# Final norm, scores and shared expert of an early-fusion model with tokens on partitions, the residual added in the eviction, and the normed rows stored by the norm

**Trace summary.** How to read it: one execution, slowest core, us unless ns; L and a number is a source line. 1 busy time by engine, 2 the same in 40 slices (tenths; PEclk the granted TensorE clock), 3 DMA queues, 4 the chain that set the end, 5 groups by cost and what they waited for, 6 DMA issues and landing times. The chain is left out here.

```text
span 13541.9 us, 201184 instructions
## 1 busy us (share of the span) xinstructions
PE 11900.2 (88%) x53560; PEld 6601.2 (49%) x53560; DVE 12672.3 (94%) x7562; ACT 11185.8 (83%) x23486; POOL 12133.6 (90%) x3795
## 2 busy tenths in 40 slices
PE   7888888888888888888888888888888888888899
PEld 5444444444444444444444444444444444444776
DVE  4999999999999999999999999999999999999543
ACT  4888888888888888888888888888888888888311
POOL 3999999999999999999999999999999999999034
PEclk8999999999999999999999999999999999999889
DMA  4555555555555555555555555555555555555123
GB/s 130 161 165 162 165 162 161 167 161 170 165 166 162 163 162 162 167 160 167 162 167 166 165 165 161 166 159 166 161 166 161 162 168 163 169 164 157 48 58 72
DMA packets 794394, 2099.99 MB, mean 155 GB/s; under 512 B 97604, under 2 KB 382340, under 8 KB 791552
## 3 DMA queue, kind: packets, MB, share of 16 engines
q1 hardware_dynamic: 697072, 1688.67, 35.6%
q0 software_dynamic: 95808, 403.86, 15.2%
q10 hardware_dynamic: 720, 0.55, 0.0%
HBM read 1419.25 MB, written 288.23 MB: 126 GB/s over the span
## 5 line engine op out<-in xcount | busy, mean ns | idle before, releaser
L990 POOL TENSOR_TENSOR dbu<-dtu_rep,b_rep 128x1944 f32<-128x1944 f32 x2056 | 9132.4, 4510 | 148.5 <-DMA dtu_rep<-dtu_rows 101.6
L925 DVE TENSOR_TENSOR_SCAN h<-ps,dbu 128x972 f32<-128x972 f32 x4109 | 8707.3, 2165 | 178.1 <-ACT ps L701 159.2
L701 ACT ACTIVATE ps<-dt_rep,A_cur 128x323 f32<-128x323 f32 x12327 | 5906.1, 522 | 901.2 <-DVE h L925 808.8
L519 PE MATMUL ps<-h,fold 128*32 128x486 f32 x16408 | 3454.8, 588 | 130.4 <-POOL h L999 119.6
L933 DVE TENSOR_TENSOR h<-h,ps 128x1944 f32<-128x1944 f32 (+2 forms) x2052 | 3455.9, 1695 | 3.0 <-PE ps L506 3.0
L999 POOL TENSOR_TENSOR h<-h,c_rep 128x972 f32<-128x972 f32 (+1 forms) x769 | 2239.6, 2975 | 8.4 <-DVE h L925 4.8
L603 PE MATMUL ps<-u_raw,w_cv 128*128 128x162 f32 (+7 forms) x8256 | 1802.2, 371 | 19.1 <-ACT terms L745 10.5
L603 PEld LDWEIGHTS ps<-u_raw,w_cv 128*128 128x128 f32 x8256 | 1360.0, 190 | 491.9 <-ACT terms L745 149.3
L519 PEld LDWEIGHTS ps<-h,fold 128*32 128x32 f32 x16408 | 754.2, 110 | 1628.7 <-issue 1345.2
L590 PE MATMUL ps<-x_norm,w_u 96*128 96x324 f32 (+1 forms) x4144 | 995.4, 384 | 243.0 <-ACT x_R L732 178.5
L506 PE MATMUL ps<-xp_rows,sel_c 16*128 16x324 f32 x2052 | 830.1, 484 | 332.1 <-DVE h L933 320.9
(11 more groups left out here) (189 smaller groups left out, 11608.0 us busy)
## 6 DMA issues: line engine op xcount, KB each, us to landing
dt_rep<-dt_rows SPq DMA_DIRECT2D x1028, 486.0 KB, 6.4
dtu_rep<-dtu_rows SPq DMA_DIRECT2D x1028, 486.0 KB, 6.0
sums<-terms POOLq DMA_DIRECT2D x258, 972.0 KB, 6.7
b_rep<-b_rows SPq DMA_DIRECT2D x1029, 162.0 KB, 5.8
sums<-sums POOLq DMA_DIRECT2D x258, 486.0 KB, 4.5
dtu_rows<-terms SPq DMA_DIRECT2D x258, 486.0 KB, 2.8
dt_rows<-sums SPq DMA_DIRECT2D x257, 486.0 KB, 3.5
c_rep<-b_rows SPq DMA_DIRECT2D x771, 162.0 KB, 2.8
```

The source lines that it names most:

```text
L519: mm = pe.matmul(y_ps[32 * r:32 * r + 32, half, :], fold[:, :], flat(h, step)[:, half * YW:(half + 1) * YW], start=(s < NR), stop=(s == la ...
L701: ins = act.activation(decay[s % 2][:, it * L + 1:(it + 1) * L], dt_rep[:, s % NR, it, 1:L], ACT.Exp, scale=A_cur[:, it * N + s:it * N + s ...
L925: dve.tensor_tensor_scan(flat(h, s), decay[s % 2], flat(dbu, s), 0.0, ALU.mult, ALU.add).then_inc(s_scan, 1)
L990: pool.tensor_tensor(steps(dbu, s, 2), steps(dtu_rep, r, 2), each(b_rep[:, q, :], 2), ALU.mult).then_inc(s_dbu, 1)
```

**Old kernel.**

| what | value |
|---|---|
| median of 3 runs | 13,553.63 us (13,551.23 to 13,554.96) |
| the profiled execution | 13,543.7 us, span 13,541.9 us |
| busy in the span | VectorE 94%, GpSimd 90%, TensorE 88%, ScalarE 83% |
| mean granted TensorE clock | 0.965 of full speed |
| embedding and first norm | 0 to about 152 us |
| scan layers | about 152 to 12,517 us |
| final norm and scores | about 12,517 to 12,657 us; TensorE clock 0.50 to 1.00 by stretches of 10 us |
| shared expert and search | about 12,657 to 12,848 us; 12,680 to 12,840 us at clock 1.00, TensorE busy 40.0 of each 40 us, VectorE 20.0 to 23.9 |
| placing, then the experts | to 12,930 us, then to the end |

**Reference program.**

```python
h = tok(x, W, b)                                   # 16 images, 196 patches each, to 192 channels
h = concatenate([h, txt], axis=1)                  # 16 x 324 tokens x 192, all float32
h = h + mamba_16_layers(layernorm(h))              # ends with rmsnorm(out, final_norm_w)
n = layernorm(h)
scores = sigmoid(n @ gate_weight.T)                # 5184 tokens x 16 experts
topk_score, topk_ids = top_k(scores.T, 648)        # each expert takes 648 tokens
y = scatter_add(expert_ffn(n[topk_ids]) * topk_score)
shared = (silu(n @ Ws_g.T) * (n @ Ws_u.T)) @ Ws_d.T
return h + y + shared
```

**Patch.** The embedding keeps the residual with tokens on partitions: ScalarE copies it from PSUM into `h_tok`, which is stored in a new layout of `h_rows`. The final norm works on `x_R` in place: VectorE scales, GpSimd adds the residual, VectorE measures with bn_stats and normalises into `n_tok`, which is stored in `n_rows` right there; TensorE then turns it into `nrm` by ScalarE's evictions. The orders of ScalarE and VectorE run over three iterations for one group. In the shared expert the products with the doubled identity and the transposes go, and one VectorE operation with `x_R` as its second input evicts and adds the residual. The diff is cut;

```diff
-                kept = h_rows.rearrange("p (c t) -> p c t", c=2)
-
-                def store(i):
-                    at = slice(2 * (i - N_EDGE) * L, 2 * (i - N_EDGE + 1) * L)
-                    sp.wait_ge(s_ev, 2 * (i + 1))
-                    sp.dma_start(kept[:, :, at], x_T[:, :, at]).then_inc(s_st, 16)
+                def store(b):
+                    sp.wait_ge(s_kept, b + 1)
+                    sp.dma_start(h_rows[:, b * ROW:(b + 1) * ROW], h_tok[b % 2][:, :, :].rearrange("p c d -> p (c d)")
+                                 ).then_inc(s_st[b % 2], 16)
...
                 def root(b):
                     act.wait_ge(s_mom, b + 1)
                     wait(act, s_nrm, b - 1)
+                    wait(act, s_st[b % 2], 16 * (b // 2))
+                    act.copy(h_tok[b % 2][:, 0:2, :].rearrange("p c d -> p (c d)"), turned[:, 2 * (b % 2), 0:2 * H])
+                    act.copy(h_tok[b % 2][:, 2, :], turned[:, 2 * (b % 2) + 1, 0:H]).then_inc(s_kept, 1)
...
+                def load(b):
+                    wait(sp, s_stream, b - RES + 1)
+                    sp.dma_start(res[b % RES][:, :], h_rows[:, b * ROW:(b + 1) * ROW]).then_inc(s_h[b % RES], 16)
+
+                def store(b):
+                    sp.wait_ge(s_nrm, b + 1)
+                    rows = n_rows[b * L:(b + 1) * L, :].rearrange("(s p) d -> p s d", p=TS)
+                    sp.dma_start(rows[:, :, 0:H], n_tok[b % GS][:, :, :]).then_inc(s_st[b % GS], 16)
+                    sp.dma_start(rows[:, :, H:256], n_tok[b % GS][:, :, 128:H]).then_inc(s_st[b % GS], 16)
+
...
+                def turn(b):
+                    pe.wait_ge(s_nrm, b + 1)
+                    wait(pe, s_ev, 2 * (b - 1))
+                    for half in range(2):
+                        for c in range(TPL):
+                            mm = pe.transpose(turned(b, half)[:, c * TS:(c + 1) * TS],
+                                              n_tok[b % GS][:, c, half * HC:(half + 1) * HC], ident[0:TS, 0:TS])
+                        mm.then_inc(s_turn, 1)
+
+                def gate(b):
+                    pe.wait_ge(s_ev, 2 * b + 2)
                     wait(pe, s_ge, b - 3)
-                    pe.wait_ge(s_stream, 2 * b + 2)
-                    for c in range(2):
-                        mm = pe.matmul(total(b), ones96[:, :], x_T[:, c, tokens(b)], start=(c == 0), stop=(c == 1))
...
+                for b in range(B):
+                    turn(b)
+                    if b % GS > 0:
+                        gate(b - 1)
+                    if b % GS == GS - 1:
+                        gate(b)
...
+            @block.gpsimd
+            def _(pool):
+                for b in range(B):
+                    pool.wait_ge(s_scaled, b + 1)
+                    pool.wait_ge(s_h[b % RES], 16 * (b // RES + 1))
+                    pool.tensor_tensor(row(b), row(b), res[b % RES][:, :], ALU.add).then_inc(s_stream, 1)
...
+                def squares(g):
+                    wait(act, s_sq, g)
+                    for b in range(GS * g, GS * (g + 1)):
+                        for c in range(TPL):
+                            at = b * TPL + c
+                            ins = act.activation(square[:, at % (GS * TPL), :], piece(b, c), ACT.Square, accum_out=ss_x[:, at:at + 1])
+                    ins.then_inc(s_sq, 1)
+
+                def log_x(g):
+                    act.wait_ge(s_sq, g + 1)
+                    act.activation(group(rs_x, g), group(ss_x, g), ACT.Ln, bias=cst["eps"][0:TS, 0:1], scale=1.0 / H
                                    ).then_inc(s_lnx, 1)
 
...
+                def root_x(g):
+                    act.wait_ge(s_lnx, g + 1)
+                    act.activation(group(rs_x, g), group(rs_x, g), ACT.Exp, scale=-0.5).then_inc(s_rsx, 1)
+
+                def log_n(g):
+                    act.wait_ge(s_mom, GS * (g + 1))
+                    act.activation(group(rs_n, g), moments[:, g * GS * TPL:(g + 1) * GS * TPL, 1], ACT.Ln,
+                                   bias=cst["eps"][0:TS, 0:1]).then_inc(s_lnn, 1)
+
+                def root_n(g):
+                    act.wait_ge(s_lnn, g + 1)
+                    act.activation(group(rs_n, g), group(rs_n, g), ACT.Exp, scale=-0.5).then_inc(s_rsn, 1)
+
+                def evict(b):
+                    for half in range(2):
+                        act.wait_ge(s_turn, 2 * b + half + 1)
+                        act.copy(nrm[:, half, b * L:(b + 1) * L], turned(b, half)).then_inc(s_ev, 1)
...
-                for g in range(N_G + 1):
-                    now, last = g < N_G, g > 0
-                    if now:
-                        for i in range(GS):
-                            square_x(GS * g + i)
+                squares(0)
+                for k in range(N_G + 3):
                     act.preload_act_table_set(LOG_SET)
-                    if last:
-                        for i in range(GS):
-                            log_n(GS * (g - 1) + i)
-                    if now:
-                        for i in range(GS):
-                            log_x(GS * g + i)
+                    if k < N_G:
+                        log_x(k)
+                    if 2 <= k < N_G + 2:
+                        log_n(k - 2)
                     act.preload_act_table_set(MAIN_SET)
-                    if last:
-                        for i in range(GS):
-                            root_n(GS * (g - 1) + i)
-                    if now:
-                        for i in range(GS):
-                            root_x(GS * g + i)
-                        for i in range(GS):
-                            scale_x(GS * g + i)
-                    for i in range(GS):
-                        if last:
-                            exp_gate(GS * (g - 1) + i)
-                    for i in range(GS):
-                        if now:
-                            square_n(GS * g + i)
-                act.mul(keep["two"][:, :], ident[0:HC, 0:HC], 2.0)
+                    if k < N_G:
+                        root_x(k)
+                    if 2 <= k < N_G + 2:
+                        root_n(k - 2)
+                    if k + 1 < N_G:
+                        squares(k + 1)
+                    if 2 <= k < N_G + 2:
+                        for b in range(GS * (k - 2), GS * (k - 1)):
+                            evict(b)
+                            if b > GS * (k - 2):
+                                exp_gate(b - 1)
+                        exp_gate(GS * (k - 1) - 1)
...
             def _(dve):
-                def add_residual(b):
-                    dve.wait_ge(s_h[b % RES], 16 * (b // RES + 1))
-                    for c in range(2):
-                        dve.wait_ge(s_flip, 2 * b + c + 1)
-                        dve.scalar_tensor_tensor(out=x_T[:, c, tokens(b)], in0=flipped(b, c), scalar=fw[:, c:c + 1],
-                                                 in1=res[b % RES][:, c, :], op0=ALU.mult, op1=ALU.add).then_inc(s_stream, 1)
-
-                def centre(b):
-                    dve.wait_ge(s_sum, b + 1)
-                    for c in range(2):
-                        dve.scalar_tensor_tensor(out=nrm[:, c, tokens(b)], in0=total(b), scalar=-1.0 / H,
-                                                 in1=x_T[:, c, tokens(b)], op0=ALU.mult, op1=ALU.add).then_inc(s_cen, 1)
+                def scale(b):
+                    dve.wait_ge(s_rsx, b // GS + 1)
+                    for c in range(TPL):
+                        at = b * TPL + c
+                        ins = dve.scalar_tensor_tensor(out=piece(b, c), in0=piece(b, c), scalar=rs_x[:, at:at + 1],
+                                                       in1=fw[:, :], op0=ALU.mult, op1=ALU.mult)
+                    ins.then_inc(s_scaled, 1)
+
+                def measure(b):
+                    dve.wait_ge(s_stream, b + 1)
+                    wait(dve, s_mom, b - 1)
+                    for c in range(TPL):
+                        ins = dve.bn_stats(stats[b % 2][:, c, :], piece(b, c))
+                    ins.then_inc(s_stat, 1)
+                    dve.wait_ge(s_stat, b + 1)
+                    for c in range(TPL):
+                        ins = dve.bn_aggr(moments[:, b * TPL + c, :], stats[b % 2][:, c, :])
+                    ins.then_inc(s_mom, 1)
 
                 def normalise(b):
-                    dve.wait_ge(s_rsn, b + 1)
-                    dve.tensor_tensor(nrm[:, :, tokens(b)], nrm[:, :, tokens(b)],
-                                      rs_n[b % GS][:, :].unsqueeze(1).broadcast_to([HC, 2, L]), ALU.mult).then_inc(s_nrm, 1)
+                    dve.wait_ge(s_rsn, b // GS + 1)
+                    wait(dve, s_turn, 2 * (b - GS) + 2)
+                    wait(dve, s_st[b % GS], 32 * (b // GS))
+                    for c in range(TPL):
+                        at = b * TPL + c
+                        ins = dve.tensor_scalar(n_tok[b % GS][:, c, :], piece(b, c), moments[:, at, 0:1], rs_n[:, at:at + 1],
+                                                ALU.subtract, ALU.mult)
```

(139 more changed lines are left out.)

53 lines of the change are left out of this document (1 added, 52 removed).

**Effect.** About level: a run takes 0.48% less time than it did.

The kernel after takes 13,488.19 us (median of 5 runs, 13,478.52 to 13,492.97) against 13,551.23 us (median of 5, 13,544.64 to 13,554.96): a ratio of 0.9952, with a 95% interval of 0.9938 to 0.9967, or 63 us less. Its profiled execution took 13,488.19 us, span 13,486.4 us, mean granted TensorE clock 0.965.

What follows compares the result with a forecast made beforehand. The last stages bound the change: VectorE's queue in the norm stage, TensorE in the shared expert. 13,554 - 43 (norm) - 29 (shared expert) + 4 (embedding) = 13,486 us, between 13,456 and 13,518.

Steps and rivals of the forecast that it cites:

- 43 for the norm stage: Final norm and scores: a group spread over three iterations takes 97 us instead of 140, so 43 us off.
- 29 for the shared expert: Shared expert, bound by TensorE: doubled-identity products (0.43 us) and transposes (0.17) go, 0.60 x 48 = 29 us off.
- 4 for the embedding: Embedding: two added PSUM copies a sequence on ScalarE hide, except for the last two sequences; 4 us more.
- What remains is VectorE's own queue: Final norm and scores: in the new order VectorE's queue is the limit, 97 us for the stage instead of 140.
- 4.3 us a sequence: Norm stage: VectorE's scales, normalising passes, bn_stats and bn_aggr, three each, with waits of small steps; 69 us for sixteen.
- waits of small steps: Norm stage: waits between VectorE's small operations, claimed as included in the 4.3 us per sequence; no separate size given.
- the tail that I had priced at 12: End of the norm stage: the last group's evictions, gates and transposes add 12 us (10 as first listed for the start).
- three times 4 us: Norm stage, theory for ScalarE's roots moved earlier: each of three later groups gives back 4 us, stage about 87 us.
- The way to the other side: VectorE's chain exceeds TensorE's shared-expert step by 0.4 us (19 back), norm stage 180 us; total 13,588; slower: chance 0.03.

**Why the prediction was right, and where its steps missed.**

The forecast was 13,486 us, as 13,554 less 43 for the norm stage, less 29 for the shared expert, plus 4 for the embedding; measured were 13,488 us. The two main gains are real, but the closeness of the total is partly luck. The stages that the change touches gained 55.8 us in the profiled executions, where the forecast's terms come to 68; the unchanged scan layers alone scatter by 25 us. One step, what limits the norm stage, was wrong, one was mis-sized by the clock, and the embedding's 4 us came mostly from something else than was argued.

**Main cause, held in size.** The kernel is faster mainly because the final-norm stage fell from 138.9 to 98.8 us, and did so again in second profiles (138.7 and 98.8). The shared expert gave another 19.6 us in one profile and 23.8 in a second, and the embedding took back 3.9 and 6.9. These sums, 55.8 and 56.8 us, are most of the 63 us between the medians (interval of the ratio 0.9938 to 0.9967). The norm stage's 40.1 us were forecast as 43. ScalarE's order is worth much of them: with that order alone drawn together, so that a group's second roots and evictions come one round behind its squares instead of two, the stage took 122.0 us, 23.2 more. The other 16.9 us, up to the 138.9 of before, are left for the layout (no sums by products with ones, no second squares, no roots of 324 columns) and for VectorE's order, which that run left as in the kernel after. These two were not taken apart, so no run shows what the layout alone is worth.

**"What remains is VectorE's own queue": wrong.** I had counted VectorE's passes at 69 us and added 10 for the start, 6 for the sigmoids and 12 for the last group to get 97. The start took 7.5 us, the sigmoids 6.4, and from VectorE's last work on the third group's sigmoid to the end of the stage it was 12.8, with the last group's sigmoid in it. The passes were busy for 54.7 us, 58 with the short waits between them. Not in the sum were 17.5 us in which VectorE waited for ScalarE's second-norm roots. The passes came out too high because I multiplied the mean durations by the counts, although neighbouring operations overlap: the busy times of the same kinds of pass in the profile of before (19.4 us for 48 normalising passes, 14.3 for 48 bn_stats, 5.0 for 48 bn_aggr) give 2 x 19.4 + 14.3 + 5.0 = 58 us. The four passes alone made up all of my 4.3 us a sequence, so the "waits of small steps" had no term. (Groups overlap at their ends by some 2 us, so the measured terms add up to a little over 98.8.) Who waited for whom in the norm stage of after (us in total, times, longest us):

```profile
DVE f_ntok L1516 <- ACT f_rsn L1453: 17.5, 3, 12.2
...
DVE x_R L1495 <- ACT f_rsx L1444: 12.4, 1, 12.4
...
DVE s_tok L1522 <- ACT s_tok L1462: 9.1, 1, 9.1
```

Of the 12.4 us, 7.5 lie inside the stage, and the 9.1 us belong to the tail that I had priced at 12.

VectorE's queue is the limit only at the start: from its first scaling to the first normed rows it has no wait over 0.4 us, and TensorE begins 29.6 us into the stage. From there on the stage is paced by a ring through three engines. The timeline of TensorE shows its period, with the idle time before an operation in brackets:

```profile
12564.55 2.40 PE L1394 MATMUL f_ps<-ident,f_ntok 108*96 108x108 f32 x12 [4.78 <-DVE f_ntok L1516]
...
12581.87 2.40 PE L1394 MATMUL f_ps<-ident,f_ntok 108*96 108x108 f32 x12 [4.48 <-DVE f_ntok L1516]
...
12599.20 2.40 PE L1394 MATMUL f_ps<-ident,f_ntok 108*96 108x108 f32 x12 [4.48 <-DVE f_ntok L1516]
```

Each group takes 17.3 to 17.6 us. For 12.8 us of that TensorE makes transposes and gate products without a gap, at a granted clock of 0.50, and ScalarE's evictions and exponentials wait for it. For the remaining 4.5 us TensorE waits for the normed rows, which wait for ScalarE: only behind its last exponential does ScalarE come to the second roots.

```profile
12594.75 0.26 ACT L1462 ACTIVATE s_tok<-f_ps 108x48 f32<-108x48 f32 x1 [1.90 <-PE f_ps L1404]
12595.02 1.28 ACT L1466 ACT_TABLE_LOAD   x1
12596.32 0.30 ACT L1448 ACTIVATE f_rsn<-f_moments,eps 108x12 f32<-108x12 f32 x1
12596.64 1.28 ACT L1471 ACT_TABLE_LOAD   x1
12597.93 0.21 ACT L1453 ACTIVATE f_rsn<-f_rsn 108x12 f32<-108x12 f32 x1
```

VectorE had measured this group by 12,579.1, had nothing left to do at 12,586.0 and stood idle for 12.2 us until the root came at 12,598. With those roots moved earlier in ScalarE's queue, and nothing of VectorE's changed, the stage fell from 98.8 to 92.5 us; a stage bound by VectorE's queue throughout would not have moved. It did not fall by three times 4 us, because in that run one group waited for VectorE's queue and the last one for TensorE. The forecast's 97 came out near 98.8 by luck: passes set 11 us too high stood in for 17.5 us of waiting. What the 12.8 us would be with TensorE at full clock was not tested.

The Trainium skill (ScalarE: Activation LUTs, What ACT_TABLE_LOAD costs) gives a switch of tables 1283 ns for the load and about 1380 ns for a drain. The trace agrees with the load at 1.28 us; a drain does not show here, as the load at 12,595.02 starts right at the end of the exponential (12,594.75 + 0.26) and the logarithm starts 0.02 us behind the load. The two loads of a round therefore cost 2.6 us in the ring, by the rows.

**Shared expert, 29 us: right mechanism, mis-sized by the clock.** A step at full clock went from 3.94 to 3.36 us, 0.58 where I had 0.60 for the products with the doubled identity and the transposes. With the same products put back on TensorE the step was 3.91 us, and the stage 19.1 us longer. From 12,640 to 12,770 us of after TensorE was busy in 10.0 of each 10 us at full clock and VectorE in 6.6 to 8.5. So TensorE is the limit and the eviction on VectorE stays under it, as forecast. But the stage fell by 19.6 us and not by 29, because after spent its first 23 us at a granted clock of 0.50, the 1.2 GHz level, where before spent 4 us. With TensorE given products that nothing uses ahead of the stage, so that the clock was at 1.00 from the first product, the stage took 166.7 us, 10.8 less than in after. The 197.1 us of before hold 4 us at half clock, so about 195.1 at full clock; 195.1 - 166.7 = 28.4 us bears out the 29.

How long this cold stretch is varies. Two profiles of after had 23 and 14 us, three variants with nearly the same instructions just ahead of the stage 9, 18 and 4 us, two profiles of before 4 and 4 us. In the five profiles with the new shared stage unchanged, the cold time costs half its length: 166.7 us with none, 168.7 with 4, 173.3 with 14, 175.3 with 18, 177.5 with 23. In all of these with a cold stretch TensorE ran transposes and 16-column gate products at 0.50 until a few us before, and then products of 324 columns almost without a gap. The Trainium skill (TensorE: Matmul & The Clock Gate, Part 1: The HAM clock gate) says that the number of slow products at a kernel's start differs between runs of one kernel; here the start is that of a stage, and the trace agrees, with 23 and 14 us in two executions of after. Before differs ahead of the stage. In both of its profiles the clock rose to 1.00 in each of the four groups of the norm stage, in three of them while TensorE made products of 324 columns with ones and in the first just ahead of these, and it was last at 1.00 about 13 us ahead of the shared expert. In every profile of the new code it was at 0.50 from the first transposes of the norm stage to its end, but for the last 5 us of the run with added products. Stretches of 10 us, two of before and one of after (stretch, its length, busy time and instructions of TensorE, of its weight loads, VectorE, ScalarE and GpSimd, the granted clock, the DMA share, GB/s):

```profile
12630.00:12640.00 10.00, 6.75 (x24) 3.56 (x22) 3.88 (x8) 6.80 (x10) 0.00 (x0) 0.97 0.00 0
12640.00:12650.00 10.00, 8.74 (x48) 8.71 (x48) 4.58 (x6) 2.10 (x7) 0.00 (x0) 0.54 0.00 0
```

```profile
12600.00:12610.00 10.00, 10.00 (x59) 10.00 (x57) 3.27 (x9) 3.99 (x11) 0.00 (x0) 0.50 0.50 132
```

Whether that is why before's cold stretch was 4 us both times is not shown: one variant of the new code, at 0.50 throughout its norm stage, had 4 us too.

**Embedding, 4 us: right size, mostly another reason.** I had let the new copies hide behind the patch products except for the last two sequences. The layers' first operation came at 157.6 instead of 153.7 us, and between 156.4 and 160.7 in the other profiles of the new code. The steps of the last two sequences did not grow: their roots follow each other after 3.7 us in both kernels. But TensorE's last patch products start at 133.5 instead of 130.7 us, 2.7 us of the 3.9: in after TensorE waited four times for patches to be loaded (0.49, 0.57, 0.16 and 0.36 us; the rest of the 2.7 is not traced), in before not once from 78 us on. One sequence's copies ahead of its root (0.6 us) and a later end of the stores (0.6 us) are the rest. Why the patches came later is not shown; the loads and the new stores share SyncE's queue. The copies from PSUM take 478 and 323 ns, 0.8 us a sequence:

```profile
L294 ACT COPY tok_h<-tok_turned 108x384 f32<-108x384 f32 x16 | 7.7, 478 | 23.0 <-DVE tok_moments L226 23.0
L295 ACT COPY tok_h<-tok_turned 108x192 f32<-108x192 f32 x16 | 5.2, 323 | 0.0
```

**The way to the other side came only in small.** The forecast's bad case was a VectorE chain slower than TensorE's step in the shared expert, and GpSimd and VectorE slowing each other in the norm stage to 180 us. The first did not come. Of the second there is a trace: in three of the four groups one scaling of VectorE's that began beside GpSimd's addition took 1.55 us, and seven others 0.63 to 0.64, where a scaling alone took about 0.41; each of the long three ended within 0.3 us of the addition. Together this is about 5 us in the stage. GpSimd's addition of 576 elements took 1.47 us (forecast 1.4), and VectorE waited for it 2.8 us in all.

**What to carry to other kernels.**

When a stage in which no engine is full is rewritten, follow one group around the ring of engines rather than adding up the busiest queue: here a sum of VectorE's passes gave the right total with the wrong limit, and only moving ScalarE's roots showed it. Take the busy time of a group of operations, and not its mean duration times the count, where neighbours overlap. Work that an engine has in its queue in front of what others wait for (here evictions and exponentials in front of 0.5 us of roots and 2.6 us of table loads) costs as much as a slow operation. A cut on TensorE is worth its full size only at the clock that the stage will have; read the granted clock at its start, and in more than one profile.

**What the runs showed of the hardware.**

- The stretch at a granted clock of 0.50 ahead of the rise to 1.00 was 23 and 14 us in two executions of the same program, though TensorE was busy in nearly all of it (3.84 to 4.00 of each 4 us in the first).
- TensorE was busy in 10.0 of 10 us at 0.50 with transposes and gate products of 16 columns (12,600 to 12,610 us of after, 59 matmuls); being busy alone did not bring the clock up there.
- A VectorE operation with two SBUF inputs that began beside a GpSimd addition of 1.5 us took 1.55 us instead of about 0.41 and ended within 0.3 us of the addition, in three of the four groups.
- A table load of ScalarE took 1.28 us with 0.02 us between it and its neighbours.
- The scan layers, the same code in all kernels, took 12,359.7 to 12,384.7 us: a spread of 25 us, larger than several of the effects read here from the stages.
